# One-layer language-model tower (attention, routed experts): the attention biases projected once, row masks added early, last addition in halves, a new order

**Profiler page.** The page is one execution under the profiler, slowest core; times in us unless marked ns, Lnnn a source line. Parts: engine busy times, 40 slices in busy tenths (PEclk is TensorE's granted clock), DMA queues, the critical chain, the costliest instruction groups (busy, mean ns, idle before and its releaser), DMA issues.

```text
span 412.7 us, 7675 instructions
## 1 busy us (share of the span) xinstructions
PE 358.0 (87%) x2288; PEld 323.9 (78%) x2288; DVE 255.0 (62%) x857; ACT 179.5 (43%) x430; POOL 221.5 (54%) x285
## 2 busy tenths in 40 slices
PE   0247889989899999999999999999999999999910
PEld 0135878968769988988997997999979999999900
DVE  2535369687898679769868956844466323324851
ACT  2245546466357365546737636434232233233200
POOL 6873025483682666644546355265636766556660
PEclk9999899999999999999999999999999999999965
DMA  6995001020122223112112012121432443447973
GB/s 90 203 185 27 2 0 14 32 53 8 53 63 56 77 78 53 59 39 60 45 35 78 29 50 67 31 70 58 126 96 79 118 118 106 126 106 256 355 279 114
DMA packets 30303, 36.04 MB, mean 87 GB/s; under 512 B 6811, under 2 KB 24642, under 8 KB 30264
## 3 DMA queue, kind: packets, MB, share of 16 engines
q1 hardware_dynamic: 22424, 21.85, 18.9%
q0 software_dynamic: 7840, 13.72, 13.9%
HBM read 18.85 MB, written 18.06 MB: 89 GB/s over the span
## 4 chain that ended last, share of the span: by engine, by line
PE 78%; DMA 6%; POOL 5%; DVE 4%; issue 3%; ACT 3%; SPq 0%; POOLq 0%; DVEq 0%; ACTq 0%
PE F L1376 8%; PE F L1378 8%; PE F L1354 5%; PE B L1268 5%; PE B L1283 4%; PE F L1334 3%; PE F L1335 3%; PE A L1376 3%; PE A L1378 3%; PE F L1345 2%; DMA G<-in_coords,rows 2%; PE F L1346 2%; PE F L1308 2%; POOL dispatched L596 2%; PE B L1257 2%
## 5 line engine op out<-in xcount | busy, mean ns | idle before, releaser
L596 POOL DMA_INDIRECT dispatched<-ZD,IDX x64 | 62.6, 978 | 76.5 <-DVE ZD L1000 45.0
L1376 PE MATMUL F<-W,XT 128*128 x200 | 49.6, 329 | 1.2 <-ACT XT L756 1.1
L611 POOL DMA_INDIRECT routed<-HY,XG x40 | 39.4, 986 | 20.6 <-issue 12.3
L1378 PE MATMUL F<-W,XT 128*128 x200 | 48.9, 326 | 0.0
L756 ACT ACTIVATE XT<-F 128x512 f32<-128x512 f32 x26 | 15.6, 599 | 64.1 <-PE F L1354 64.1
L611 POOL DMA_INDIRECT routed<-HY,IDW x30 | 30.2, 1008 | 21.0 <-POOL IDW L605 8.6
L530 POOL DMA_INDIRECT G<-in_coords,rows x32 | 31.4, 981 | 10.3 <-issue 7.2
L1376 PEld LDWEIGHTS F<-W,XT 128*128 128x128 f32 x200 | 34.6, 190 | 2.9 <-issue 2.2
L1378 PEld LDWEIGHTS F<-W,XT 128*128 128x128 f32 x200 | 35.2, 190 | 0.0
L574 POOL TENSOR_TENSOR s<-mm,nhalf 128x4 f32<-128x4 f32 x8 | 8.3, 1040 | 36.3 <-DVE mm L861 36.2
L1268 PE MATMUL B<-V,PT 128*128 128x192 f32 x128 | 23.2, 329 | 0.9 <-ACT PT L708 0.9
(11 more groups left out here) (272 smaller groups left out, 1053.1 us busy)
## 6 DMA issues: line engine op xcount, KB each, us to landing
XG<-dispatched SPq DMA_DIRECT2D x70, 97.0 KB, 2.0
out_y<-ACC SPq DMA_DIRECT2D x8, 384.0 KB, 4.8
Fw<-routed SPq DMA_DIRECT2D x4, 384.0 KB, 6.5
Pr<-routed SPq DMA_DIRECT2D x3, 384.0 KB, 5.0
PT<-routed SPq DMA_DIRECT2D x3, 384.0 KB, 6.5
V<-routed SPq DMA_DIRECT2D x3, 384.0 KB, 4.7
Y<-routed SPq DMA_DIRECT2D x3, 384.0 KB, 6.4
dispatched<-ZD,IDX POOLq DMA_INDIRECT x64, 2.6
```

The source lines that it names most:

```text
L596: pool.indirect_dma_start(out=disp, out_offset=bass.IndirectOffsetOnAxis(ap=IDX[g % 2][:, c, r:r + 1], axis=0), in_=ZD[g % 2][:, c, r, :], ...
L611: pool.indirect_dma_start(out=routed, out_offset=bass.IndirectOffsetOnAxis(ap=to, axis=0), in_=HY[ring][:, t, :], in_offset=None, bounds_c ...
L1376: pe.matmul(dst, src[:, t * P:(t + 1) * P], W0f[:, bass.ds(at, D)], start=True, stop=False, skip_group_check=True)
L1378: last = pe.matmul(dst, src[:, (2 + t) * P:(3 + t) * P], W1f[:, bass.ds(at, D)], start=False, stop=True, skip_group_check=True)
```

**Starting point.**

| what | before |
|---|---|
| time, median of 3 | 415.91 us (414.12 to 417.26) |
| time of the profiled execution | 415.44 us |
| its span | 412.7 us |
| TensorE matmul busy | 358.0 us (87%), 2288 instructions |
| VectorE / ScalarE / GpSimd busy | 255.0 / 179.5 / 221.5 us |
| TensorE busy in 0:20, 20:40 | 2.31, 10.93 us |
| TensorE busy in 40:80, 80:120 | 37.21, 35.44 us |
| TensorE busy in 120:280 (four stretches of 40), 280:320, 320:360 | 160.00, 39.66, 39.63 us |
| TensorE busy in 360:380, 380:395, 395:413 | 19.66, 12.29, 0.91 us |
| TensorE's first instruction (first group's transposes, L1187) | at 13.16 us |
| one matmul of the output projection (L1283, 128 to 192 columns) | 326 ns |
| GpSimd copy of 128x768 (L587) | 857 ns |
| DMA share in 380:395 | 1.00 |

**Task.**

```python
def _L0_tok_ref(token_ids, basin_coords, proj_w, norm_w):       # (16, 256) ids, BASIN_DIM 64, D 192
    emb = jnp.einsum('bsk,dk->bsd', basin_coords[token_ids], proj_w)
    rms = jnp.sqrt(jnp.mean(emb * emb, axis=-1, keepdims=True) + 1e-8)
    return emb / rms * norm_w

def _L0_attn_ref(x, Wq, bq, Wk, bk, Wv, bv, Wc, bc):
    q = jnp.einsum('bsd,ed->bse', x, Wq) + bq
    k = jnp.einsum('bsd,ed->bse', x, Wk) + bk
    v = jnp.einsum('bsd,ed->bse', x, Wv) + bv
    att = jax.nn.softmax(jnp.einsum('bqd,bkd->bqk', q, k) * nd ** (-0.5), axis=-1)
    y = jnp.einsum('bqk,bkd->bqd', att, v)
    y = jnp.transpose(y, (0, 2, 1)).reshape(B, S, nd)
    return jnp.einsum('bsd,ed->bse', y, Wc) + bc

def _L0_ffn_ref(x, w_fc_sh, w_proj_sh, w1, w2, router_w, balance_bias):
    shared = _mlp(x, w_fc_sh, w_proj_sh)                        # square(relu(x @ w)) @ w'
    scores = _sigmoid(xf @ router_w.T)
    _, idx = jax.lax.top_k(scores + balance_bias, 2)            # 2 of 8 experts
    tw = jnp.take_along_axis(scores, idx, axis=-1)
    tw = tw / (tw.sum(-1, keepdims=True) + 1e-20)
    ...                                                         # routed: the chosen experts, weighted by tw
    return shared + routed.reshape(Bx, Tx, Cx)

h = _L0_tok_ref(...)
h = h + _L0_attn_ref(_layernorm(h), ...)
h = h + _L0_ffn_ref(_layernorm(h), ...)
```

**Change tried.** The bias of V is copied into the layout of `Y`, which is still empty, and sent once through the output projection; with `bc` added this gives `CB`, the rows that both biases add. The bias matmuls of all groups go. GpSimd multiplies each group's first residual by its scale and adds `CB` to it (`base`), and the second residual becomes one addition per half group. The addition of the row masks leaves `scatter` and becomes a job of its own (`mask`). The two fetches of `routed` have a semaphore each; the last group's second addition and its store are done in halves. The places in all queues (`AT`, `JOBS`) are new.

```diff
+HALF = TR * D // 2
...
     "pe": {
-        "GT": (0, 3, 22, 42, 61, 91, 120, 149),
-        "E": (1, 4, 24, 44, 62, 93, 122, 151),
-        "XT": (2, 13, 35, 60, 75, 104, 133, 162),
+        "CB": 0,
+        "GT": (1, 4, 23, 43, 63, 89, 114, 139),
+        "E": (2, 5, 25, 45, 65, 91, 116, 143),
+        "XT": (3, 15, 37, 57, 76, 102, 131, 158),
...
     "dve": {
-        "TAB": 0,
-        "WEI": ((3, 10, 31, 56, 78, 111, 141, 171), (1, 8, 28, 52, 76, 108, 138, 168)),
-        "BN": ((4, 11, 33, 58, 81, 112, 142, 172), (2, 9, 29, 53, 77, 109, 139, 169)),
-        "XN": (5, 14, 38, 63, 86, 116, 146, 176),
...
     "pool": {
...
-        "NUM": (8, 15, 42, 59, 72, 91, 106, 121),
-        "RMS": (11, 20, 28, 45, 60, 77, 96, 111),
-        "LN": (12, 21, 29, 46, 61, 79, 97, 112),
-        "LN2": (22, 37, 54, 73, 92, 107, 122, 135),
-        "DBL": (25, 39, 56, 76, 95, 110, 125, 138),
+        "PRO": 4,
+        "LN": (11, 20, 31, 49, 67, 86, 101, 116),
+        "RMS": (12, 21, 32, 50, 68, 87, 102, 118),
+        "BASE": (14, 23, 33, 51, 69, 88, 103, 119),
+        "NUM": (16, 24, 44, 64, 79, 100, 115, 132),
+        "LN2": (25, 42, 59, 80, 96, 112, 128, 142),
+        "DBL": (28, 47, 61, 83, 98, 114, 130, 143),
...
+        "MSK": (-1, -1, -1, -1, -1, -1, -1, -1, -1, -1, -1, -1, -1, -1, -1, -1, -1, -1, -1, -1, 162, 164, 165, 168,
+            169, 173, 174, 176, 178, 180, 181, 184, 185, 186, 187, 188, 190, 192, 195, 196),
...
...
         WC = sb("WC", [P, 4, D])
-        BVC = sb("BVC", [P, 2 * D], f32r)
+        CB = sb("CB", [P, TR, D])
...
         raw0 = ACC[:, 6:8, :, :].rearrange("p n r d -> p (n r d)")
-        rQK0, rQK1, rWV0, rWV1, rB = [raw0[:, lo:hi] for lo, hi in ((0, 384), (384, 768), (768, 960), (960, 1152), (1152, 1536))]
+        rQK0, rQK1, rWV0, rWV1, bvb, bcb = [raw0[:, lo:hi] for lo, hi in ((0, 384), (384, 768), (768, 960), (960, 1152), (1152, 1344),
+                                                                         (1344, 1536))]
...
                 sp.dma_start(rWV1[half:half + DR, :], w_v[P:D, :]).then_inc(s_raw[2], 16)
-            sp.wait_ge(s_zero, 2)
-            for row in (0, 32):
-                sp.dma_start(rB[row:row + 1, 0:D], b_v.rearrange("(a n) -> a n", a=1)).then_inc(s_raw[2], 16)
-                sp.dma_start(rB[row:row + 1, D:2 * D], b_c.rearrange("(a n) -> a n", a=1)).then_inc(s_raw[2], 16)
+            sp.dma_start(bvb, b_v.partition_broadcast(P)).then_inc(s_braw, 16)
+            sp.dma_start(bcb, b_c.partition_broadcast(P)).then_inc(s_braw, 16)
+            sp.wait_ge(s_zero, 1)
...
                 for c in range(2):
-                    sp.dma_start(RY[h][c], routed_v[c, g]).then_inc(s_ry[h], 16)
+                    sp.dma_start(RY[h][c], routed_v[c, g]).then_inc(s_ry[h][c], 16)
 
             def store(g):
-                sp.wait_ge(s_all, g + 1)
-                sp.dma_start(out_v[g, :, :], flat(ACC[:, g, :, :])).then_inc(s_out, 16)
+                if g < STEPS - 1:
+                    sp.wait_ge(s_all, g + 1)
+                    sp.dma_start(out_v[g, :, :], flat(ACC[:, g, :, :])).then_inc(s_out, 16)
+                    return
+                for h, at in enumerate((0, HALF)):
+                    sp.wait_ge(s_all, g + 1 + h)
+                    sp.dma_start(out_v[g, :, at:at + HALF], flat(ACC[:, g, :, :])[:, at:at + HALF]).then_inc(s_out, 16)
...
                         store(g)
-            sp.wait_ge(s_out, 16 * STEPS)
+            sp.wait_ge(s_out, 16 * (STEPS + 1))
 
         @block.gpsimd
         def _(pool):
-            pool.memset(rB, 0.0).then_inc(s_zero, 1)
...
 
+            def base(g):
+                pool.wait_ge(s_xn, g + 1)
+                pool.wait_ge(s_xna, g + 1)
+                pool.wait_ge(s_sr, 2 * g + 2)
+                if g == 0:
+                    pool.wait_ge(s_cb, 2)
+                pool.tensor_tensor(Fw[g % 2][:, :, :], Fw[g % 2][:, :, :], sr1[g % 2][:, :].unsqueeze(2).to_broadcast([P, TR, D]),
+                                   ALU.mult).then_inc(s_base, 1)
+                pool.wait_ge(s_base, 2 * g + 1)
+                pool.tensor_tensor(Fw[g % 2][:, :, :], Fw[g % 2][:, :, :], CB[:, :, :], ALU.add).then_inc(s_base, 1)
             def rms(g):
                 if g >= 2:
-                    pool.wait_ge(s_h2, 2 * g - 2)
+                    pool.wait_ge(s_base, 2 * g - 2)
...
 
+            def mask(u):
+                w, k, n = UNITS[u]
+                ring = SLOT[u]
+                if before_in_slot(u) is not None:
+                    pool.wait_ge(s_scat[ring], scattered(before_in_slot(u)))
+                pool.wait_ge(s_xg[ring], scattered(u))
+                pool.wait_ge(s_mask, FLUSHES.index(w) + 1)
+                pool.tensor_tensor(IDW[ring][:, 0:n], XG[ring][:, 0:n, D:D + 1].rearrange("p t o -> p (t o)").bitcast(i32),
+                                   MASK[:, FLUSHES.index(w), k:k + n], ALU.add).then_inc(s_idw[ring], 1)
             def scatter(u):
                 w, k, n = UNITS[u]
                 ring, pair = SLOT[u], PAIR_OF["T", u]
                 pool.wait_ge(s_xg[ring], scattered(u))
                 if w in FLUSHES:
-                    pool.wait_ge(s_mask, FLUSHES.index(w) + 1)
-                    pool.tensor_tensor(IDW[ring][:, 0:n], XG[ring][:, 0:n, D:D + 1].rearrange("p t o -> p (t o)").bitcast(i32),
-                                       MASK[:, FLUSHES.index(w), k:k + n], ALU.add).then_inc(s_idw[ring], 1)
...
             act.activation(QK1h[:, :], rQK1, ACT.Copy).then_inc(s_whi, 1)
-            act.wait_ge(s_raw[2], 112)
+            act.wait_ge(s_raw[2], 48)
             act.activation(WV0h[:, :], rWV0, ACT.Copy).then_inc(s_whi, 1)
             act.activation(WV1h[:, :], rWV1, ACT.Copy).then_inc(s_whi, 1)
-            act.activation(BVC[:, :], rB, ACT.Copy).then_inc(s_whi, 1)
...
                 act.wait_ge(s_ri, 2 * g + c + 1)
+                if g == 0:
+                    act.wait_ge(s_bias, 2)
...
                 dve.tensor_tensor(lo[:, :], src, hi[:, :].bitcast(f32), ALU.subtract).then_inc(s_wlo, 1)
-            dve.wait_ge(s_whi, 5)
-            dve.tensor_tensor(BVC[32:33, :], rB[32:33, :], BVC[32:33, :].bitcast(f32), ALU.subtract).then_inc(s_wlo, 1)
...
 
+            def spread():
+                dve.wait_ge(s_braw, 32)
+                for q in range(QT):
+                    for c in range(SG):
+                        last = dve.tensor_copy(Y[:, q, :, c, :], bvb.rearrange("p (a c) -> p c a", c=3))
+                last.then_inc(s_bv, 1)
+            def bias_rows():
+                for c in range(2):
+                    dve.wait_ge(s_bias, c + 1)
+                    dve.tensor_tensor(CB[:, 2 * c:2 * c + 2, :], two(B[c]), bcb.unsqueeze(1).to_broadcast([P, 2, D]), ALU.add)\
+                        .then_inc(s_cb, 1)
             def residual(g, c):
                 dve.wait_ge(s_wc, 2 * g + c + 1)
-                dve.wait_ge(s_sr, 2 * g + 2)
-                for r in (2 * c, 2 * c + 1):
-                    last = dve.scalar_tensor_tensor(ACC[:, g, r, :], Fw[g % 2][:, r, :], sr1[g % 2][:, r:r + 1],
-                                                    two(B[c])[:, r % 2, :], ALU.mult, ALU.add)
-                last.then_inc(s_h2, 1)
+                dve.wait_ge(s_base, 2 * g + 2)
+                dve.tensor_tensor(ACC[:, g, 2 * c:2 * c + 2, :], two(B[c]), Fw[g % 2][:, 2 * c:2 * c + 2, :], ALU.add)\
+                    .then_inc(s_h2, 1)
...
                 acc = flat(ACC[:, g, :, :])
-                dve.wait_ge(s_ry[h], 32 * (n + 1))
+                dve.wait_ge(s_ry[h][0], 16 * (n + 1))
                 dve.wait_ge(s_sa, 2 * g + 2)
                 dve.tensor_tensor(acc, acc, RY[h][0], ALU.add).then_inc(s_add, 1)
                 dve.wait_ge(s_add, g + 1)
-                dve.tensor_tensor(acc, acc, RY[h][1], ALU.add).then_inc(s_all, 1)
+                dve.wait_ge(s_ry[h][1], 16 * (n + 1))
+                for at in (0, HALF) if g == STEPS - 1 else (0,):
+                    end = HALF if g == STEPS - 1 and at == 0 else TR * D
+                    dve.tensor_tensor(acc[:, at:end], acc[:, at:end], RY[h][1][:, at:end], ALU.add).then_inc(s_all, 1)
 
             W = AT["dve"]
             for now in range(END):
                 if now == W["TAB"]:
                     tables()
+                if now == W["YB"]:
+                    spread()
+                if now == W["CB"]:
+                    bias_rows()
...
 
-            def bias2(bank, cols):
-                pe.matmul(two(bank), ones[:, :], BVC[:, cols].unsqueeze(1).to_broadcast([P, 2, D]), start=True, stop=False,
-                          skip_group_check=True)
...
                 if g == 0 and c == 0:
-                    pe.wait_ge(s_wlo, 5)
+                    pe.wait_ge(s_wlo, 4)
                 pe.wait_ge(s_qkl, 3 * g + 2 + c)
-                bias2(A[c], slice(0, D))
                 for r in range(2):
                     tok = slice((2 * c + r) * P, (2 * c + r + 1) * P)
```

(84 more changed lines are left out.)

**After the run.** Change in run time: +5.4%.

The changed kernel takes 437.34 us (median of 4, 435.31 to 441.51) against 416.05 us before; the ratio is 1.054, 95% interval 1.050 to 1.058.

The account below looks back on a forecast made before the run. The prediction took TensorE, busy 239.3 of 240 us from 120 to 360 us, to bound the kernel there, with front and tail bound by other things. It summed -11 +14 +1 -2.5 = +1.5, about 417.5 us, range 408 to 425.

Parts of the forecast that it names:

- The front: Head of TensorE's queue: bias projections wait for all eleven loads, first QK product moves from 30.3 to 43 to 45 us; +14 us.
- the first step that failed: TensorE's queue: 32 bias matmuls removed, 12.5 us by recorded durations, counted as 10.5 to 12 us saved; -11 in the sum.
- the second step that failed: GpSimd: two added 128x768 operations per group, 1 to 2 us each, mostly beside TensorE; 0 to 2 us, +1 in the sum.
- The tail: After the last fetch, with its two additions and store: halves and earlier masks save 2 to 3 us; -2.5 in the sum.
- The prediction's rival: New order fills 7.4 us of idle (40 to 120 us) and more front delay: about 408 us; faster by over 1%: 0.25.

**Why the prediction was wrong.**

The forecast was 417.5 us, within 1% of before, with 425 us as its upper bound. The kernel takes 437.3 us, 21.3 us more than before. The main cause, the largest single part, is the wait that the change puts at the head of TensorE's queue, for eleven loads where the one-time projections need four: 11.7 us when it was taken out of the changed kernel (425.6 us), 12.1 us when it alone was put into the kernel before (427.4 against 415.3 us). The second is GpSimd's two added operations per group: 10.3 us when they too were taken out (415.3 us). What is left of the change, new order, bias matmuls removed, halves and masks, is worth nothing together: that kernel and the one before take the same 415.3 us. The prediction had the wait about right; what it had wrong are the other two large terms, the bias matmuls and GpSimd.

**The front: right, and set somewhat too high.** The prediction said that the projections of the biases wait for all eleven loads, the last of which lands at 26.8 us, and that the first QK product moves from 30.3 us to 43 to 45. It started at 44.2 us. The cost was set at 13 to 15 us; two runs measured 11.7 and 12.1. The eight projections took 5.2 us, not 2.6, where TensorE had stood idle for 26 us before them; the prediction named 5 us as possible. The same instructions took 2.87 us later in the kernel.

**The bias matmuls: the first step that failed.** The prediction priced them by their recorded durations, 0.338 and 0.442 us, 12.5 us in all, and counted on 10.5 to 12. Left out of the kernel before, with nothing else changed, they were worth nothing (416.2 against 416.0 us). Two things were wrong. A recorded matmul overlaps the next: the bias matmul held TensorE for 0.18 to 0.26 us, which makes an estimated 6.4 us for 32. The Trainium skill, "TensorE: Matmul & The Clock Gate", section "Single matmul latency", has a constant of some 170 ns in the latency of a single bf16 matmul besides the time for its columns; the distances in this trace agree for the bias matmul too (a recorded 0.34 us, 0.18 us to the next start). And the stretch from 120 us on was taken for a queue in which less work means an earlier end "almost one for one". Without the bias matmuls TensorE stood still longer, above all before 100 us (10.5 instead of 8.4 us between 40 and 380 us), and the granted clock fell to 1.2 GHz for some microseconds behind two pauses before 120 us, which cost another 5.2 us. That together is 7.3 us in the profiled execution, about as much as was removed. Why the clock fell is open: one of these pauses was 1.88 us long, and behind a pause of 1.87 us at the same place of the kernel before it stayed at full speed.

**GpSimd: the second step that failed.** The prediction estimated the two operations at 1 to 2 us each, which was right (1.47 and 1.81 us), and then counted 0 to 2 us for all eight groups, because they run beside TensorE for the most part. Measured: 10.3 us. With GpSimd held at the same places by three small operations of nearly the same total length (2.96 instead of 3.39 us), the kernel took 419.3 us, so by the medians 3.9 us come from its queue (the interval allows 2 to 8 us): dispatches (the writes of rows sorted by expert) stand behind `base`, the two operations, and in one group they started 2.0 us after all that they wait for was there. The other 6.4 us came only with the large operands. With these, small operations of VectorE stood still until GpSimd's operation ended (1.00 and 1.68 us instead of 0.17), and eight casts took 4.8 us instead of 1.4. Six operations held up in this way lie in the chain of work that ended last, in the changed kernel as well, and are 7.7 us longer together than without GpSimd's operations. The Trainium skill, "SBUF — State Buffer", section "SBUF: two separate sides", has GpSimd and certain VectorE operations (those in a two-port mode or with two SBUF inputs) share a port pair that one of them holds for a whole instruction. The ends of these operations agree with that; but beside powers of 128x4 on GpSimd, 1.0 us each, the same cast kept its 0.17 us, so here the rule did not hold for every GpSimd operation. That the stalls make up all of the 6.4 us is inferred and was not tried by itself; the form of the residual and its wait for `base` changed along with them, though no listed wait of VectorE was ended by `base` and the residual's own time fell from 11.7 to 8.9 us. Counted in TensorE's time, the 10.9 us between the spans of the two kernels with and without the operations (423.4 and 412.5) are 7.3 us of idle time in 40:380 (18.5 against 11.2) and 3.4 us of work lost to a lower clock (what the granted clock lacked to 1.00, summed over stretches of 10 us in 40:380, is 6.8 against 3.4 us).

**The tail: smaller.** Halves and masks were to save 2 to 3 us. Four traces with the halves and the two semaphores have 7.6 to 7.7 us from the landing of the last scatter to the end, four without have 8.9 to 9.1 us, so they save 1.2 to 1.5 us; they were not run alone. A gain from the earlier masks does not show: from the last matmul to that landing it is 7.7 us instead of 7.6.

**The new order: no effect.** The prediction's rival had it fill the idle time. Put alone into the kernel before, it changed nothing (415.8 against 415.3 us).

The sum was -11 for the bias matmuls, +14 for the front, +1 for GpSimd and -2.5 for the tail. With what was measured it is 0 + 12 + 10 - 1: the bias matmuls and GpSimd together account for 20 us of error, and the kernel was 19.8 us above the forecast. The errors of the front and the tail, -2 and +1, nearly cancel; that is luck.

**What to carry to other kernels.**

Work done once must not wait, at the head of an in-order queue, for loads that it does not need: give its own loads a semaphore, or put it where its inputs have landed; a front moved by 10.6 us (the wait alone) moved the end by 12.1 us, and one moved by 12.9 us (the wait taken out of the changed kernel) moved it by 11.7 us. A matmul is worth the distance to the next start, not its recorded duration, and even that only where the engine has no pauses that could grow in its place. Before elementwise work is given to a half idle GpSimd, look at what waits behind it in its queue and at what small operations VectorE has on a critical chain beside it.

**What the runs showed of the hardware that was not expected.**

- Some small VectorE operations with operands in SBUF stood still while GpSimd worked on 128x768 operands: the cast of 128x8 had 170 to 173 ns without, and up to 1.74 us with them. A reciprocal of 128x4 beside them kept its 0.17 us. Powers of 128x4 on GpSimd, 1.00 to 1.05 us each, did not hold the cast up (171 ns).
- The kernel without bias matmuls had a mean granted clock of 0.955 to 0.964 in its ten executions, the kernel before 0.960 to 0.983 in thirteen beside them, all but one above 0.966. A pause of 1.84 us of TensorE was followed by 1.2 GHz from about 95 to 100 us; a pause of 1.30 us at the same place of the kernel before was not. But of two pauses of 1.87 and 1.88 us, at the next such place of the two kernels, only that of the kernel without bias matmuls was followed by a lower clock. So the length of the pause does not decide it alone; what does was not tried.
